# Matmuls that nobody reads, in five gaps of TensorE

## The diff under test

Matmuls on data that lies in SBUF are added on TensorE at five places; their results go to a PSUM bank that is free there and are not read. Twelve of 128 columns stand at the very start, three of 512 columns after the aggregation, four before the first layer norm, and three and two around the small matmul that precedes the second layer norm.

```diff
+            def keep_warm(o, count):
+                for _ in range(count):
+                    mm(o.rearrange("p (m n) -> p m n", m=NB), ones[:, :], adjs[:, :, :])
+
+            pe.wait_ge(s["pool_c"], pool_first)
+            for _ in range(12):
+                mm(bank[6][:, 0:P], ones[:, :], ident[:, :])
             pe.wait_ge(s["dch"], at["diag"])
...
             ins.then_inc(s["setup_pe"], 1)
 
+            pe.wait_ge(s["h_stored"], T)
+            keep_warm(bank[5][:, :], 3)
             pe.wait_ge(s["in_w2"], 48)
...
             ins.then_inc(s["setup_pe"], 1)
+            keep_warm(bank[6][:, :], 4)
             pe.wait_ge(s["o_stored"], T)
             norm("1")
...
             pe.wait_ge(s["gates_read"], n_gate)
+            keep_warm(bank[6][:, :], 3)
             pe.wait_ge(s["dch"], at["ladiag"])
             for e in range(EB):
                 ins = mm(bank[7][:, e * P:(e + 1) * P], ones[:, :], dgs[:, e, :])
             ins.then_inc(s["setup_pe"], 1)
+            keep_warm(bank[6][:, :], 2)
             norm("2")
```

## The computation

```python
x = _layernorm(x + _L0_gnn_ref(x, adj, ...))   # A_hat @ x, W1, batch norm, relu, W2, batch norm
x = _layernorm(x + _L1_gnn_ref(x, adj, ...))   # two adj @ (x W) layers, then LSTMs over windows of 1 to 4
x = _layernorm(x + _L2_gnn_ref(x, W, adj))     # masked attention, 4 heads
x = _layernorm(x + _L3_gnn_ref(x, ..., src, dst))  # edge softmax and scatter
```

## The kernel as it stood

| what | value |
|---|---|
| time, median of 3 | 926.97 us (923.82 to 927.01) |
| the profiled execution's own time | 926.02 us |
| its span | 924.2 us |
| mean granted clock of TensorE | 0.969 |
| TensorE busy (PE) | 831.4 us, 90% |
| VectorE busy (DVE) | 673.1 us, 73% |
| ScalarE busy (ACT) | 636.0 us, 69% |
| share of the chain that ended last | PE 59%, DVE 17%, ACT 12% |

### One profiled run, no edit

One profiled execution on the slowest core, in us unless ns is written; L12 is line 12 of the kernel. 1 busy time (PEld: TensorE's weight loads), 2 busy tenths in 40 slices (PEclk: granted clock), 3 DMA queues, 4 the chain that ended last, 5 costly groups with the idle time before them and its releaser, 6 DMA issues.

```text
span 924.2 us, 17241 instructions
## 1 busy us (share of the span) xinstructions
PE 831.4 (90%) x4880; PEld 638.0 (69%) x4880; DVE 673.1 (73%) x1679; ACT 636.0 (69%) x1454; POOL 150.1 (16%) x226
## 2 busy tenths in 40 slices
PE   5998798988899899999995768999999988997996
PEld 4663336988678789997782226666766653997995
DVE  5338886767698878877668957888888866456674
ACT  2556595555897776876554648999999979442576
POOL 1000001110000201000000024555444410112110
PEclk9998999999999999999997989999999999998898
DMA  4251001000000000000000026665555500000023
GB/s 103 77 188 71 0 0 46 1 0 1 24 1 1 23 1 1 1 1 0 1 1 0 0 65 142 138 137 121 121 120 121 130 2 0 1 0 1 24 69 91
DMA packets 37793, 42.20 MB, mean 46 GB/s; under 512 B 5360, under 2 KB 23920, under 8 KB 37232
## 3 DMA queue, kind: packets, MB, share of 16 engines
q1 hardware_dynamic: 36320, 41.17, 17.8%
q10 hardware_dynamic: 1296, 0.42, 0.3%
q0 software_dynamic: 128, 0.00, 0.0%
HBM read 12.21 MB, written 4.19 MB: 18 GB/s over the span
## 4 chain that ended last, share of the span: by engine, by line
PE 59%; DVE 17%; ACT 12%; issue 9%; SPq 1%; DVEq 1%; DMA 1%; ACTq 1%
PE bank L1114 56%; ACT ring L1022 4%; PE bank L1336 2%; DVE ring L672 2%; ACT hl_hi L959 2%; DVE pts L765 1%; DVE ring L731 1%; ACT y_hi L979 1%; DVE hl_lo L717 1%; DVE ring L707 1%; DVE ring L747 1%; DVE X L634 1%; SPq L388 1%; DVE hl_hi L715 1%; ACT ring L940 1%
## 5 line engine op out<-in xcount | busy, mean ns | idle before, releaser
L1002 ACT ACTIVATE ring<-bank,bl 128x512 f32<-128x512 f32 (+1 forms) x252 | 154.3, 650 | 58.6 <-PE bank L1114 57.9
L1022 ACT ACTIVATE ring<-ring,den 128x256 f32<-128x256 f32 x256 | 127.4, 501 | 15.8 <-DVE den L747 15.6
L747 DVE CUSTOM_DVE_ANT_0 ring<-bank,mbias 128x256 f32<-128x256 f32 x256 | 96.3, 418 | 28.1 <-PE bank L1114 28.1
L1114 PE MATMUL bank<-hl_hi,w_hi 128*128 128x512 f32 (+1 forms) x252 | 93.7, 372 | 5.1 <-DVE hl_lo L717 2.8
L1114 PE MATMUL bank<-hl_lo,w_hi 128*128 128x512 f32 (+1 forms) x252 | 93.4, 371 | 0.0
L1114 PE MATMUL bank<-hl_hi,w_lo 128*128 128x512 f32 (+1 forms) x252 | 93.2, 370 | 0.0
L438 POOL COPY ring<-X 128x512 f32 (+1 forms) x48 | 31.6, 659 | 322.8 <-PE bank L1114 197.7
L1336 PE MATMUL bank<-ident,ring 128*128 128x128 f32 x512 | 78.2, 276 | 4.6 <-DVE pts L765 1.7
L482 POOL CAST stk<-spl 32x1024 fp32r<-32x1024 f32 x64 | 66.1, 1033 | 92.1 <-DVE spl L783 82.6
L1114 PE MATMUL bank<-stk 128*128 128x256 f32 x256 | 71.9, 364 | 8.0 <-DVE den L747 6.3
L1114 PE MATMUL bank<-ring,cent 128*128 128x512 f32 x96 | 55.0, 660 | 19.4 <-DVE ring L733 9.1
(11 more groups left out here) (213 smaller groups left out, 2151.1 us busy)
## 6 DMA issues: line engine op xcount, KB each, us to landing
stk<-spl SPq DMA_DIRECT2D x192, 128.0 KB, 2.4
ring<-in_x_tok SPq DMA_DIRECT2D x32, 128.0 KB, 2.2
X<-in_x_feat SPq DMA_DIRECT2D x4, 1024.0 KB, 8.9
out_x<-ring SPq DMA_DIRECT2D x32, 128.0 KB, 1.8
ring<-in_wih_t SPq DMA_DIRECT2D x4, 256.0 KB, 2.7
ring<-in_whh_t SPq DMA_DIRECT2D x4, 256.0 KB, 3.0
adjs<-in_adj SPq DMA_DIRECT2D x1, 256.0 KB, 3.0
adjt<-in_adj_t SPq DMA_DIRECT2D x1, 256.0 KB, 3.6
```

Source lines behind the costliest of these rows:

```text
L747: ins = dve.tensor_tensor_reduce(pr(j0)[:, h * N:(h + 1) * N], bank[3 + j0 % 2][:, h * N:(h + 1) * N], mbias[:, r, h, :], -1.0, -NEG, ALU. ...
L1002: act.activation(ring[:, 2 * gate + u, 0:width], bank[2 * gate + u][:, 0:width], ACT.Tanh if gate == 2 else ACT.Sigmoid, bias=bl[:, p - 1, ...
L1022: ins = act.activation(pr(j0)[:, h * N:(h + 1) * N], pr(j0)[:, h * N:(h + 1) * N], ACT.Exp, scale=-1.0, bias=den[:, j0, h:h + 1], accum_ou ...
L1114: return pe.matmul(o, l, r, start=first, stop=last)
```

## Measured

The kernel needs nearly the same time, 0.47% less.

The changed kernel took 921.79 us (median of 7 runs, 920.27 to 922.45) against 926.5 us before (median of 7, 922.55 to 927.01). The ratio is 0.9953, 95% interval 0.9936 to 0.9970: about 4.4 us faster. The spans of the two profiled executions are 920.6 and 924.2 us, the mean granted clocks 0.976 and 0.969.

A forecast was written before the change was run, and what follows sets the result against it. It took TensorE's half-clock starts behind gaps to lie on the path, counting only what each stage waits for. Terms of 1.7, 1.3, 1.7 and 1.3 sum to 6.0 us; 926.97 less 6.0 gives 921.0 us, range 917.5 to 925.0.

The forecast's parts named there:

- Start: Start of the kernel: at full clock the first 16 aggregation records need 3.5 us, not 5.35; about 1.7 us gained.
- layer2: Start of layer2: VectorE's first store delays the third tile; two tiles end at about 83.1 instead of 84.4, 1.3 us gained.
- Norm 1: First layer norm: the first multiplication waits 2.51 us for two slow matmuls, each about 0.85 us too long; 1.7 us gained.
- Norm 2: Second layer norm: the 0.74 us wait before the first multiplication, plus perhaps 0.6 from the small matmul ahead; 1.3 us gained.
- Nothing else changes: Rest of the kernel: each stage behind hands its end on, so the 6.0 us are all on the path.
- The way to slower: Before layer2: three dummies take 5.1 us at half clock, outlast the 3.32 us gap, nothing gained elsewhere; 928.8 us, slower 0.05.

## Review

### Why the prediction was right in the time and wrong in the terms

The prediction said 921.0 us, 6.0 us less than before, from a clock held up at four places. The measured time was 921.79 us, with the ratio 0.9953. Direction and range were right, and the measured 0.47% fell just short of the 0.5% that it had called likelier than not. The terms were not right. That the total came so close is luck: the start gave nothing, norm 2 gave less than half, and an attention stage that the prediction had left out made up for part of it.

**The main cause of the measured gain** is the clock held at full speed behind three of the gaps: about 2.8 us in the pair of traces, where layer2 became shorter by 0.85 us, norm 1's start by 1.42 us and norm 2's by 0.57 us. In all 25 runs with the four later groups the mean granted clock was 0.973 to 0.982, in all others listed 0.964 to 0.973. With one column in every dummy the clock was at 0.50 behind all three gaps again. The page "TensorE: Matmul & The Clock Gate" of the Trainium skill, section "What's actually happening", says that half speed is the default and that activity releases it; these rows agree.

What this is worth in time is less sure than the traces suggest. With the four later groups and no start group the kernel took 922.33 us (920.63 to 922.86), with one column in every dummy 923.35 us (922.51 to 925.48) and with the start group alone 923.54 us (922.39 to 924.66), all beside the same runs of the kernel before: a difference of 1.0 and 1.2 us. Against twelve one-column matmuls that only shift the instruction stream (ratio 0.9982, beside other runs of the kernel before) the difference is 0.27% or 2.5 us, uncertain by 2 us. So between 1.0 and 2.8 us are the clock's; why the times show less than the traces was not found. About as much came with added instructions of any kind: the three kernels that did not hold the clock in these gaps still gained 0.18 to 0.25%, 1.3 to 2.6 us.

**Start, predicted 1.7 us of gain: failed.** The step was that dummies in the empty first 8.7 us carry the clock into the aggregation. They ended at 7.2 us; between them and the aggregation at 10.97 us stood only one small matmul, and the clock fell between 10 and 11 us. The 16 first records took 6.77 us instead of 5.35. Without the start group the ratio was the same (0.9955), and with the start group alone it was 0.9977, about that of the shifted instruction stream (0.9982), so the twelve dummies were worth nothing measurable. With nine more dummies that fill the time up to the aggregation the 16 records took 3.72 us and the ratio was 0.9925. The gain was there to be had, and larger than predicted, but the group stopped too early.

**layer2, predicted 1.3 us: right mechanism, 0.85 us.** VectorE's tables did hold back the third tile, as said: the first store came 3.96 us after the first W2 matmul, before 3.94. The sum compared ends of matmuls; VectorE's third store came 6.90 us after the first W2 matmul, before 7.76, and 0.85 us of it were left at the first matmul of norm 1.

**Norm 1, predicted 1.7 us: 1.42 us.** VectorE's first multiplication waited 1.09 us instead of 2.51. The clock was the cause, as said. The two slow matmuls were the subtractions of the first two tiles, 3.63 us together before and 2.22 after, so each was 0.7 us too long and not 0.85; the average behind them took 1.02 us in both traces.

**Norm 2, predicted 1.3 us: 0.57 us.** The small matmul gave its half microsecond (0.71 us for four records, before 1.20). The other part failed: the wait of 0.74 us ahead of the first multiplication was still 0.61 us. The step took the clock for safe once the stage had begun, but TensorE there waits for VectorE's additions, idle for 1.10 and 0.99 us ahead of its first two matmuls, and the clock fell between 498 and 499 us. It did not have to: in a trace with nine more dummies at the start, the same groups held it through norm 2, and the first multiplication came without a wait, 6.23 us after the first matmul and not 6.88. What decides between the two was not found.

**"Nothing else changes": failed, and this added 1.4 us of gain.** In the kernel before, an instruction packet fell among the transfers for the first attention tile; one transfer issue took 1.8 us in place of 0.6, and the q-k matmul came 7.8 us behind its projection. In every kernel with added TensorE instructions it came 6.4 us behind; packets held up issues there too, but later, behind the first attention tiles, where that cost nothing. The twelve one-column matmuls alone, behind the LSTM stage, gave the ratio 0.9982 (0.9967 to 0.9997); the edge stage, 1.6 us shorter at full clock in that trace, has a part in this. The page "Runtime: NRT & Kernel Launch" of the Trainium skill, section "Instruction fetch mechanics", says that each engine fetches its instructions over a DMA queue of its own in blocks of 16 KiB, at a cost that is mostly hidden. The profile agrees on the size (25 instruction packets of one queue, 0.41 MB); here, at the first attention tile, the cost was not hidden.

**The way to slower** (the three dummies before layer2 run at half clock and outlast the gap) did not come: they took 2.82 us, and TensorE waited another 0.63 us.

**What stays open:** in norm 3 (+1.47 us after) and in the edge stage (-1.63 us after) the clock fell in one of the two traces only. Over eight traces of seven kernels, norm 3 began at half clock once, and the edge stage three times: in both traces of the kernel before, and in the one with nine more dummies at the start. Whether that is chance or belongs to the kernel before was not settled. In this pair of traces the two nearly cancel, but the edge stage is also part of what the kernels with idle or few dummies gained.

### What to carry to other kernels

Dummies help only if they last until the real work arrives; a group that ends early is thrown away, so read the granted clock in the first microseconds of the work, not in the dummies. Before crediting a change of this size to its purpose, run it with the dummies made idle (one column): a third to a half of this gain stayed when the clock was not held, while added instructions had moved the instruction stream. And sum the gain where the stage's own bound ends, since VectorE's tables and additions kept part of it in layer2 and norm 2.

### What the runs showed of the hardware

- Added instructions can change the time through the place of instruction packets alone: with twelve one-column matmuls added, the issue that had taken 1.8 us took 0.6 us, and the attention's first tile came 1.4 us sooner. In eight traces each of the 20 attention issues above 1 us (of 1536) stood beside such a packet.
- The granted clock is listed as 1.00 in the first 10 us of the kernel before, yet four records there took 1.22 us, the time that they take at 0.50 behind the LSTM stage (1.20 us; at 1.00 it is 0.71); ahead of its first change the row is no reading of the clock.
- The clock's change is not tied to the start of the kernel: with the same start, the first 16 records took 5.32, 5.35, 5.93 and 6.04 us in four traces. The same page on the clock gate, same section, says that the moment varies from run to run with where the first matmul falls; the four times fit that but do not show it.
